# Where two VectorE steps, three groups of loads and one early load stand inside a pipelined slot

### What does this kernel compute?

```python
def _L0_attn_ref(x, Wq, Wk, Wv, Wo, bo):            # first layer, causal
    q, k, v = split_heads(x @ Wq), split_heads(x @ Wk), split_heads(x @ Wv)
    scores = jnp.einsum('bhqd,bhkd->bhqk', q, k) / jnp.sqrt(jnp.float32(HD))
    scores = jnp.where(causal, -jnp.inf, scores)
    attn = jax.nn.softmax(scores, axis=-1)
    ctx = jnp.einsum('bhqk,bhkd->bhqd', attn, v)
    return ctx.transpose(0, 2, 1, 3).reshape(b, s, D) @ Wo + bo

def _L0_ffn_ref(...):                               # second layer, no mask
    hn = _layernorm(x, ln1_g, ln1_b)
    ...
    x = x + (o @ wo + bo)
    hn2 = _layernorm(x, ln2_g, ln2_b).reshape(-1, h)
    idx = jnp.argmax(hn2 @ gate_w + gate_b, axis=-1)    # one of 8 experts for each token
    mid = jax.nn.relu(jnp.einsum('th,ehf->etf', hn2, w1) + b1[:, None, :])
    y = jnp.einsum('etf,efh->eth', mid, w2) + b2[:, None, :]
    moe = y[idx, jnp.arange(hn2.shape[0])]
    return x + moe.reshape(b, s, h)

x = _layernorm(x + _L0_attn_ref(x, ...))
x = _layernorm(x + _L0_ffn_ref(x, ...))
```

### What does the change do?

The pair `REST_AT` is indexed by `n < B`, so that its second number is the first layer's. `rest` goes from behind unit 0 to behind unit 1 in the first layer and from behind unit 2 to behind unit 1 in the second; `yn` goes from behind unit 1 to behind unit 4; GpSimd's third part of q and k goes from unit 4 to unit 3. In SyncE's queue the residual's load goes ahead of the store of the first layer's output and of the maxima's rows. The second layer's weights and constants are loaded in slots 1 to 3 instead of -1 to 1, and waited for in slot 6 instead of 4. The experts' weights, 16 loads, go from two experts in each of the slots 0 to 3 to one in each of the slots 4 to 11.

```diff
-REST_AT = (2, 0)
+REST_AT = (1, 1)
...
                 sp.dma_start(w_out[:, 0], Wo).then_inc(out_in, 16)
                 sp.dma_start(bo_all[:, 0], bo.partition_broadcast(P)).then_inc(out_in, 16)
+
+            def load_second_weights():
+
                 for t, w in enumerate((wq, wk, wv)):
                     sp.dma_start(w_in[:, 1, t], w).then_inc(consts_in, 16)
                 sp.dma_start(w_out[:, 1], wo).then_inc(consts_in, 16)
...
                 if n == -1:
                     load_out_consts()
-                if n == 0:
+                if n == 1:
+                    load_second_weights()
+                if n == 2:
                     load_columns()
-                if n == 1:
+                if n == 3:
                     load_other_consts()
+                if is_job(n):
+                    load_residual(i, par, n)
                 if is_job(n - 2) and layer_of(n - 2) == 0:
                     store_x1(i, par, n)
                 if is_job(n + 1):
                     load_max(i, par, n, 1, 0)
-                if is_job(n):
-                    load_residual(i, par, n)
                 if is_job(n + 3):
                     store_parts(i, par, n, 3)
...
-                if n == 4:
+                if n == 6:
                     pe.wait_ge(consts_in, 16 * N_CONSTS)
                     pe.wait_ge(consts_ready, CONST_STEPS)
...
-                    if u == 4 and 0 <= n < E // 2:
-                        load_expert(2 * n + hf)
+                    if u == 4 and hf == 0 and 4 <= n < 4 + E:
+                        load_expert(n - 4)
...
                         if u == REST_AT[n < B] and is_job(n + 3):
                             rest_qk(*at_slot(n - 1))
-                        if u == 1 and is_job(n - 2) and layer_of(n - 2) == 0:
+                        if u == 4 and is_job(n - 2) and layer_of(n - 2) == 0:
                             normalise_y(*at_slot(n - 1))
...
-                    if u == 4 and hf == 0 and is_job(n + 3):
+                    if u == 3 and hf == 0 and is_job(n + 3):
                         third_qk(i, par, n)
```

### Where does the old version spend its time?

How to read it: one execution, slowest core, us unless ns; L and a number is a source line. 1 busy time by engine, 2 the same in 40 slices (tenths; PEclk the granted TensorE clock), 3 DMA queues, 4 the chain that set the end, 5 groups by cost and what they waited for, 6 DMA issues and landing times.

```text
span 620.9 us, 18854 instructions
## 1 busy us (share of the span) xinstructions
PE 544.1 (88%) x6051; PEld 334.1 (54%) x6052; DVE 468.3 (75%) x1352; ACT 423.3 (68%) x974; POOL 407.0 (66%) x899
## 2 busy tenths in 40 slices
PE   6998998999999998888999999999988952999992
PEld 3555555656666654444444444444444532999991
DVE  4777677887888878988888888888888443577772
ACT  2156565776777766677888888888877831888881
POOL 5346767878778877635566666666665562577773
PEclk9999798999999989999999999999999985999997
DMA  4889695665645655544555545555441104233220
GB/s 121 132 159 217 138 213 122 120 126 122 130 106 135 122 109 113 115 96 105 100 114 112 116 111 115 113 117 112 108 106 42 42 27 154 80 93 94 82 67 9
DMA packets 76794, 68.49 MB, mean 110 GB/s; under 512 B 11000, under 2 KB 67871, under 8 KB 76712
## 3 DMA queue, kind: packets, MB, share of 16 engines
q1 hardware_dynamic: 67784, 55.80, 43.0%
q10 hardware_dynamic: 6144, 5.27, 3.3%
q0 software_dynamic: 2784, 6.37, 2.9%
HBM read 44.26 MB, written 22.74 MB: 108 GB/s over the span
## 4 chain that ended last, share of the span: by engine, by line
PE 70%; DVE 13%; issue 6%; DMA 3%; POOL 2%; ACT 2%; SPq 2%; DVEq 0%; ACTq 0%; POOLq 0%
PE ps_max L528 16%; PE ps_acc L600 15%; DVE negmax L1015 7%; PE ps_x L650 5%; PE ps_max L807 4%; PE ps_acc L819 3%; PE ps_acc L674 3%; PE ps_mv L621 3%; PE ps_max L536 3%; PE ps_exp L567 2%; DVE rest L1028 2%; PE ps_exp L712 2%; PE ps_mv L819 2%; PE ps_exp L807 2%; PE ps_acc L660 2%
## 5 line engine op out<-in xcount | busy, mean ns | idle before, releaser
L1015 DVE TENSOR_REDUCE negmax<-ps_max 128x2 f32<-128x512 f32 (+1 forms) x448 | 301.0, 680 | 80.2 <-PE ps_max L536 48.8
L845 ACT ACTIVATE probs<-ps_exp 128x512 f32<-128x512 f32 x448 | 255.3, 594 | 89.6 <-PE ps_exp L567 84.2
L528 PE MATMUL ps_max<-qk_ops 61*128 61x256 bf16 (+1 forms) x1024 | 165.4, 262 | 27.3 <-DVE negmax L1015 19.4
L567 PE MATMUL ps_exp<-qk_ops 64*128 64x256 bf16 (+1 forms) x1024 | 161.5, 262 | 0.9 <-ACT probs L845 0.6
L600 PE MATMUL ps_acc<-probs,v_aug 128*32 128x256 f32 (+1 forms) x2048 | 125.6, 362 | 4.1 <-POOL probs L1352 3.9
L528 PEld LDWEIGHTS ps_max<-qk_ops 61*128 61x128 bf16 x1024 | 61.2, 95 | 109.6 <-DVE negmax L1015 53.6
L1352 POOL TENSOR_SCALAR_AFFINE_SELECT probs<-probs 128x256 f32<-128x256 f32 (+1 forms) x192 | 90.2, 482 | 30.1 <-ACT probs L845 29.1
L600 PEld LDWEIGHTS ps_acc<-probs,v_aug 128*32 128x32 f32 x2048 | 53.3, 110 | 51.9 <-issue 17.3
L1377 POOL TENSOR_TENSOR parts<-rest,parts 128x512 bf16<-128x512 f32 x32 | 37.1, 1158 | 42.9 <-ACT parts L893 42.9
L567 PEld LDWEIGHTS ps_exp<-qk_ops 64*128 64x128 bf16 x1024 | 61.6, 95 | 5.5 <-ACT probs L845 4.0
L536 PE MATMUL ps_max<-causal_g,shifted_b 64*128 64x128 bf16 (+1 forms) x384 | 60.6, 238 | 0.0
(11 more groups left out here) (147 smaller groups left out, 928.9 us busy)
## 6 DMA issues: line engine op xcount, KB each, us to landing
parts_dram<-parts SPq DMA_DIRECT2D x32, 384.0 KB, 3.3
qk_ops<-parts_dram SPq DMA_DIRECT2D x64, 192.0 KB
qk_ops<-parts_dram SPq DMA_DIRECT2D x64, 128.0 KB
trow<-rows_dram SPq DMA_DIRECT2D x39, 130.0 KB, 2.1
qk_ops<-parts_dram SPq DMA_DIRECT2D x64, 64.0 KB
x_dram<-yn SPq DMA_DIRECT2D x16, 131.0 KB, 4.8
xin<-x_dram SPq DMA_DIRECT2D x16, 131.0 KB, 2.5
xin<-in_L_attn_x_dram SPq DMA_DIRECT2D x16, 128.0 KB, 3.2
```

Source lines behind the costliest of these rows:

```text
L528: last = nc.tensor.matmul(bank[:, a * nk:(a + 1) * nk], q_ops[at:at + MAX_ROWS, r, h, blk * P:(blk + 1) * P], k_ops[at:at + MAX_ROWS, r, h ...
L567: last = nc.tensor.matmul(bank[:, w * nq:(w + 1) * nq], k_ops[at:end, r, h, kb * P:(kb + 1) * P], q_ops[at:end, r, h, q0:S], start=(w == 0 ...
L845: nc.scalar.activation(probs[:, hf, u], ps_exp[u % 2][:], ACT.Exp, scale=SCALE).then_inc(exp_done, 1)
L1015: nc.vector.tensor_reduce(dst, src, AX.X, ALU.max, negate=True).then_inc(max_reduced, 1)
```

### How long did it take before?

| what | value |
|---|---|
| time, median of 3 runs | 621.69 us (621.56 to 623.56) |
| the profiled execution: time, span | 623.0 us, 620.9 us |
| TensorE (PE) busy | 544.1 us, 88% |
| VectorE (DVE) busy | 468.3 us, 75% |
| ScalarE (ACT) busy | 423.3 us, 68% |
| GpSimd (POOL) busy | 407.0 us, 66% |
| shares of the chain that ended last | PE 70%, DVE 13%, issue 6%, DMA 3% |

### Faster or slower?

Faster: a run takes 2.7% less time than it did.

The changed kernel takes 604.89 us, median of 4 runs (603.57 to 606.75), beside 621.62 us of the kernel before on the same chip: a ratio of 0.9732, 95% interval 0.969 to 0.9773, 16.7 us less.

What follows compares the result with a forecast made beforehand. The prediction took TensorE to bound the slots. Gains of 6 us in the first layer, 3 in the second and 4 at the start summed to 13 us: 608.7 us, predicted as 609, range 601 to 616.

Steps and rivals of the forecast that it cites:

- The first layer's mechanism: First-layer slots: rest and yn moved from between the first maxima free 0.45 us of TensorE's wait in some 13 slots, 6 us.
- The forecast of a slower kernel: Steady slots: experts' loads delay q and k by a us a slot, yn delays last maxima; 626 us, slower with 0.05.
- The second layer's term: Second-layer slots: rest one unit earlier, beside the late probabilities, no work removed; 0.25 us in each of 13 slots, 3 us.
- The start's mechanism: At the start, GpSimd waits 8.9 us for the residual's load, masks behind it; earlier load, constants and experts moved: 4 us.
- 3.2 forecast: TensorE's idle time at the start that goes: some 1.8 us in the first stretch's place, 1.4 in the second.
- about 2: At the start, the us gained from a granted clock that no longer falls; it was 0.66 in one 10 us stretch.

### Why was the prediction right, and which of its steps were not?

The forecast was 609 us (601 to 616), as a sum of 13 us: 6 from VectorE's order in the first layer, 3 in the second, 4 from the start. The time is 604.89 us, 16.7 us less than before. The main cause is that TensorE, which is busy for nearly all of a slot, waits less and keeps its clock. Of the 19.1 us between the profiled executions, two stalled slots at the start gave 8.0 (17.62 and 16.42 us became 12.74 and 13.27), the second layer's slots 17 to 27 gave 4.9 (15.41 became 14.96), slots 13 to 16, where the layers change, 3.7, and the other first-layer slots up to 12 only 1.7.

- The first layer's mechanism was right: VectorE ran rest and the normalised output between the first maxima, and TensorE waited 0.57 us a slot for one of them. The gain of an undisturbed slot is 0.51 us (13.25 to 12.74, with TensorE busy 12.69), a little above the 0.45 forecast. What failed is that it needs nothing else and comes in all of some 13 slots: five slots had it. With the three engine steps moved and all loads left alone, first-layer slots 5 to 12 stayed at 13.12 to 15.22 us: the later normalised output holds its store, the old queue holds the residual's load behind that store, and GpSimd waited 22.1 us for residuals. With the loads moved and the steps left alone, nearly all these slots stayed at 13.25 us. Only both together give 12.74. The load that counts is the residual's: with all of the change except that the experts' loads stay at the start, slots 7 to 12, in which no constant or expert is loaded, took 12.74 us, and the residual's load was issued 1.8 to 3.2 us into them instead of 8.8 to 10.8 with the steps alone. The three steps were moved together in the first layer, so what each is worth there is not shown.
- The term was also cut by a cost that the forecast saw and did not charge: the experts' loads in slots 4 to 11. Slots 5 to 12 gained 0.7 us, not 8 times 0.51. With the experts loaded in the second layer instead, these slots take 102.08 us instead of 105.35 and GpSimd's waits for the residual there fall from 7.6 to 0.5 us. The forecast of a slower kernel had a whole microsecond a slot from this, through q and k; it is 0.4 us, through the residual and GpSimd's masks.
- The second layer's term was right in its mechanism and too small: 0.45 us a slot and 4.9 us over slots 17 to 27, for 0.25 and 3. With rest there put back behind the third maximum alone, slots return to 15.40 us. VectorE had stood idle 0.45 us at the new place, and that could be read from the trace of before, in the third maximum of a slot:

```profile
355.11 0.69 DVE L1015 TENSOR_REDUCE negmax<-ps_max 128x2 f32<-128x512 f32 x1 [0.45 <-PE ps_max L528]
```

- The start's mechanism was right and its size was not, and the term that was mis-sized is the clock. GpSimd waited 4.3 and 3.0 us for the residual's load, and its masks came late. 4 us were forecast, and the two stalled slots were 7.5 us over a 13.25 us slot; with all loads moved and the steps left alone they took 13.34 and 13.25 us. The idle time was right: TensorE stood 2.16 and 1.93 us in them, 3.0 more than in two undisturbed slots of before, for 3.2 forecast. But for the same work (178 to 182 matmul records) it was busy 15.46 and 14.49 us instead of 12.68, at a granted clock of 0.81 and 0.90, which is 4.6 us for the "about 2". That the experts' loads made the larger part of the delay is shown: with them alone put back into the first four slots, slot 4 takes 18.59 us, and the median is 6.6 us above that with the experts in the second layer. They are not all of it: with only the second layer's rest put back, GpSimd waited 2.27 us for the residual in slot 3, before any expert was loaded, and slot 4 took 15.81 us. With the residual's load alone moved ahead, one of the two stalls stayed (17.90 us) in the profiled execution.
- Slots 13 to 16 gave 3.7 us that the forecast did not have. Two of them, 0.7 and 0.5 us shorter, follow the engine steps alone; the largest, slot 13 from 15.34 to 12.93 us, became 13.26 with the steps alone and 13.82 with the loads alone, and is 12.92 or 12.93 in every kernel that has both. Its neighbours vary by 1 to 2 us from kernel to kernel. What made it is open.

That the sum came out near is in part luck: the first layer gave less than its 6 us, the second layer, the start and the change of layers gave more.

### What carries over to other kernels?

Put a step of an engine that others wait for behind the unit at which that engine would wait anyway; the idle time in front of its next instruction is the price that the step can save. When a step moves later, look at everything that stands behind its store in an in-order queue: here the gain of 0.51 us a slot came only with the residual's load taken out from behind that store. Bulk loads for later can be put into a stretch with slack: the same 4 MB cost 3.3 us in the first layer's tight slots and about 0.1 us in the second layer's.

### What did the runs show of the hardware?

An instruction's time can depend on what runs beside it. The pair that writes the normalised output took 0.60 us in its old place and takes 1.29 us in the new one, where GpSimd's TENSOR_TENSOR runs from 77.05 to 78.21 us and the pair from 77.36 to 78.65, so that only its last 0.44 us lie behind GpSimd's end. The Trainium skill, "SBUF — State Buffer", section "Who interferes with whom", says that VectorE and GpSimd share a pair of ports, that one that comes second blocks for the other's whole instruction, and that `tensor_scalar` can be among those that need it; the trace agrees, with 0.69 us more. It shows the block by its end, too: in another slot the pair starts 0.46 us behind GpSimd's instruction instead of 0.31 and takes 1.14 us (208.87 to 210.01, beside GpSimd's 208.41 to 209.57), and again its end lies 0.44 us behind GpSimd's.

Loads share more than their queue. The experts' loads are issued by ScalarE, and with them the store of q and k's parts on SyncE's queue lands in 5.8 us instead of 3.0 (medians of eight stores, with the experts loaded in these slots and with them in the second layer). The Trainium skill, "DMA: Bandwidth & Descriptors", section "Issuing engines are not separate DMA queues", has it that transfers of all issuers run on the same 16 engines and interleave; the trace agrees.

A stall costs more than its length. Windows of 2 us in the kernel before, around the first stall (stretch, its us, busy PE PEld DVE ACT POOL, granted clock, DMA share, GB/s):

```profile
58.00:60.00 2.00, 2.00 (x22) 0.99 (x21) 1.33 (x3) 1.21 (x3) 0.00 (x0) 1.00 1.03 261
60.00:62.00 2.00, 0.71 (x10) 0.16 (x8) 0.89 (x2) 0.80 (x2) 1.15 (x2) 1.00 0.98 300
62.00:64.00 2.00, 1.78 (x20) 1.10 (x20) 0.39 (x1) 0.59 (x1) 1.85 (x4) 0.58 0.87 192
64.00:66.00 2.00, 1.33 (x19) 0.55 (x16) 2.00 (x5) 0.60 (x2) 1.85 (x7) 0.50 0.88 140
66.00:68.00 2.00, 2.00 (x21) 0.97 (x15) 0.70 (x2) 1.13 (x3) 1.19 (x5) 0.50 0.73 128
68.00:70.00 2.00, 2.00 (x19) 1.63 (x20) 1.48 (x4) 1.43 (x3) 0.92 (x2) 0.71 0.26 61
```

TensorE is idle 2.2 us in all from 60 to 66 us, in pieces of at most 1.5 us, and the clock is granted at about half, 1.2 instead of 2.4 GHz, from 62 to 69 us. The slot lost 4.4 us by it: 1.6 more idle time than an undisturbed slot, and 2.8 more busy time for the same work.
